# Joining the first stage and moving the head rotation of the second attention into its passes

### What is the reference?

```python
x = L0_attn_hidden_states                       # (2, 1024, 512) float32
x = x + L0_attn(layernorm(x))                   # gated delta rule, 6 heads of 64
x = x + L0_ffn(layernorm(x))
x = x + L1_attn(layernorm(x))                   # softmax attention, 16 heads
x = x + L1_ffn(layernorm(x))

# L0_attn, its front
q, k, v = (silu(causal_depthwise_conv(x @ W.T)) for W in (Wq, Wk, Wv))   # 4 taps
beta = sigmoid(x @ Wb.T)
g = -exp(A_log) * softplus(x @ Wa.T + dt_bias)
gate = x @ Wg.T                                 # used as silu(gate) behind the scan
# scan over t: S = S*exp(g); u = beta*(v - k S); S = S + k u; o = q S

# L1_attn
q = ((x @ wq_d) @ wq_u).reshape(b, s, 16, 16); k = ((x @ wkv_d) @ wk_u).reshape(b, s, 16, 16)
v = ((x @ wkv_d) @ wv_u).reshape(b, s, 16, 32)
q = q*cos + rotate_half(q)*sin; k = k*cos + rotate_half(k)*sin
out = softmax(q k^T / 4) v @ wo
```

### What was edited?

The front becomes one stage, `project_front`: normalisation and the gate's product run tile by tile, with tokens loaded inside it, then the decays' small chain, then the convolution, whose taps, SiLU and store are done for each of the two sequences by itself. In `delta_rule` the output weights are loaded behind the first chunks and split later, and the decays of chunk 0 are made ahead of its keys. In `softmax_heads` two passes are rotated before the first head; during each of the first six passes every head also projects, rotates, splits and stores a quarter (256 columns) of the pass two further on. Eight plain DMAs of 16 rows (and the one of the zero row) fill a head's two stacks in place of four with a repeated source; the loop over passes is written out.

```diff
...
+def project_front(nc, stream, ident, mask, hidden, ident_in, masks_in, w_qkv, conv_w, w_gate, head_rows, qkv, beta, decay):
...
+            load_tokens(0)
+            sp.dma_start(ident[:], ident_in).then_inc(ident_arrived, 16)
+            sp.dma_start(gate_w[:], w_gate.rearrange("k p n -> p k n")).then_inc(gate_w_in, 16)
+            load_tokens(1)
+            sp.dma_start(gate_rows[:], head_rows.partition_broadcast(P)).then_inc(gate_rows_in, 16)
+            load_tokens(2)
             for q in range(3):
-                sp.sem_inc(stored[q], 16)
+                for b in range(BATCH):
+                    sp.sem_inc(stored[q][b], 16)
                 sp.dma_start(w32[q][:], w_qkv[0, q]).then_inc(arrived_w[q], 16)
+            load_tokens(3)
+            sp.dma_start(taps[:], conv_w.rearrange("p i t -> p (i t)")).then_inc(taps_arrived, 16)
+            sp.dma_start(mask[:], masks_in).then_inc(masks_arrived, 16)
...
+                    sp.wait_ge(silu_done, BATCH * n + b + 1)
+                    sp.dma_start(qkv[CT * q + tile][:, b * SEQ:(b + 1) * SEQ], rows[q][:, b, :]).then_inc(stored[q][b], 16)
...
+            high(0)
+            act.wait_ge(gate_w_in, 16)
+            act.copy(gate_hi[:], gate_w[:]).then_inc(gate_hi_done, 1)
+            high(1)
+            for i in range(TILES):
+                if i + 2 < TILES:
+                    high(i + 2)
+                gate(i)
+                if i == TILES // 2:
+                    high_weights(0, 0)
+
+            act.preload_act_table_set("natural_log_exp_and_others")
+            act.wait_ge(gate_rows_in, 16)
+            act.activation(rate[:], gate_rows[:, KEY + HEADS0:], ACT.Exp).then_inc(act_step, 1)
+            act.wait_ge(logits_done, TILES)
+            act.activation(beta[:], logits[:, :, 0:HEADS0], ACT.Exp, scale=-1.0).then_inc(act_step, 1)
+            act.wait_ge(dve_step, 2)
+            act.activation(soft[:], soft[:], ACT.Exp, scale=-1.0).then_inc(act_step, 1)
+            act.wait_ge(dve_step, 3)
+            act.activation(soft[:], soft[:], ACT.Ln).then_inc(act_step, 1)
+            act.preload_act_table(ACT.Silu)
...
+                    for b in range(BATCH):
+                        dve.wait_ge(copied, 4 * n + 2 * b + 6)
+                        dve.wait_ge(stored[q][b], 16 * tile + 16)
+                        row = rows[q][:, b, :]
+                        for i in range(CONV):
+                            at = 3 * CONV * tile + CONV * q + i
+                            tap = taps[:, bass.ds(at, 1)]
+                            src = padded[:, q, b, i:i + SEQ]
+                            if i == 0:
+                                dve.tensor_scalar(row, src, tap, None, ALU.mult).then_inc(taps_done, 1)
+                            else:
+                                dve.wait_ge(taps_done, 8 * n + 4 * b + 24 + i)
+                                dve.scalar_tensor_tensor(out=row, in0=src, scalar=tap, in1=row,
+                                                         op0=ALU.mult, op1=ALU.add).then_inc(taps_done, 1)
...
+            for i in range(SUB):
+                stats(i)
+            moments_of(0)
+            scale(0)
+            scale(1)
+            low(0)
+            dve.wait_ge(gate_hi_done, 1)
+            dve.tensor_tensor(gate_lo[:], gate_w[:], gate_hi[:].bitcast(F32), ALU.subtract).then_inc(gate_lo_done, 1)
+            for i in range(TILES):
+                if i + 2 < TILES:
+                    scale(i + 2)
+                if i:
+                    low(i)
+                if i < 2:
+                    for j in range(2):
+                        stats(SUB + 2 * i + j)
+                elif i + 6 < TILES:
+                    stats(i + 6)
+                if i in (1, 5, 9):
+                    moments_of(i // SUB + 1)
+                if i >= 3:
+                    weight(i - 3)
+                if i == TILES // 2 + 1:
+                    low_weights(0, 0)
+            for i in range(TILES - 3, TILES):
+                weight(i)
+            dve.wait_ge(logits_done, TILES)
...
+            turn(0)
+            turn(1)
+            for i in range(TILES):
+                if i + 2 < TILES:
+                    turn(i + 2)
+                gate(i)
...
+        D_BANKS = ((4, 5, 2), (1, 6, 7))
...
-            sp.dma_start(w32, w_out.rearrange("(k p) n -> p k n", p=P)).then_inc(arrived, 16)
...
             load(0)
+            start_base(0)
             load(1)
-            start_base(0)
             start_base(1)
+            sp.dma_start(w32, w_out.rearrange("(k p) n -> p k n", p=P)).then_inc(arrived, 16)
...
-            pe.wait_ge(w_lo_done, 1)
...
             sum_decays()
+            decays_between(0)
             for c in range(2):
                 turn_queries(c)
                 turn_keys_values(c)
-                decays_between(c)
+                if c:
+                    decays_between(c)
                 keys_by_keys(c)
...
+            decay_columns(0)
             exponents()
-            decay_columns(0)
+            exponent_of_decays(0)
             for c in range(2):
                 square_queries(c)
                 square_keys(c)
                 norm_logs(c)
-                exponent_of_decays(c)
+                if c:
+                    exponent_of_decays(c)
                 decay_columns(c + 1)
                 copy_queries(c)
+            act.wait_ge(arrived, 16)
+            act.copy(w_hi[:], w32).then_inc(w_hi_done, 1)
+            act.wait_ge(w_lo_done, 1)
...
+            for n in range(PASSES):
+                body(n, n == 0, n == PASSES - 1)
...
-                for first, dst, which, copies in ((0, q_stack[j], 0, 0), (0, q_stack[j], 1, 0),
-                                                  (LATENT, k_stack[j], 0, P * SEQ), (LATENT, k_stack[j], 1, P * SEQ)):
-                    at = rotated[n, 0 if copies else which, first + HALF * j:first + HALF * (j + 1), :]
-                    src = bass.AP(tensor=at.tensor, offset=at.offset, ap=[[copies, 2], [SEQ, HALF], [1, SEQ]])
-                    rows = slice(which * STACK // 2, (which + 1) * STACK // 2)
-                    sp.dma_start(dst[rows, :].bitcast(F32), src).then_inc(loaded[j], 16)
+                for at in range(4):
+                    rows = slice(HALF * at, HALF * (at + 1))
+                    for first, dst, which in ((0, q_stack[j], at // 2), (LATENT, k_stack[j], at % 2)):
+                        src = rotated[n, which, first + HALF * j:first + HALF * (j + 1), :]
+                        sp.dma_start(dst[rows, :].bitcast(F32), src).then_inc(loaded[j], 16)
...
+            def store_piece(n, j):
+                k, to = QUAD * n + j, n + PREPARED
+                sp.wait_ge(piece_hi_done, k + 1)
+                sp.dma_start(rotated[to, 0][:, piece_cols(j)], piece_hi[:].bitcast(F32)).then_inc(piece_stored[k % 2], 16)
+                sp.wait_ge(piece_lo_done, k + 1)
+                sp.dma_start(rotated[to, 1][:, piece_cols(j)], piece_lo[:].bitcast(F32)).then_inc(piece_stored[k % 2], 16)
+
+            store_prepared(0)
+            sp.wait_ge(stored[0], 32)
+            for j in range(2):
+                sp.wait_ge(zeroed, 2 * j + 2)
+                load(0, j)
+            store_prepared(1)
             place_top(0)
-            for x in range(2):
-                sp.wait_ge(stored[x], STORED)
+            sp.wait_ge(zeroed, 2 * QUAD)
+            for j in range(2, QUAD):
+                load(0, j)
+            sp.wait_ge(stored[1], 32)
             for g in range(HEADS):
+                n, j = divmod(g, QUAD)
                 if g + 1 < HEADS:
                     place_top(g + 1)
-                if g + QUAD < HEADS:
+                if has_piece(n):
+                    store_piece(n, j)
+                if n + 1 < PASSES:
                     sp.wait_ge(b_done, T * (g + 1))
-                    load(g // QUAD + 1, g % QUAD)
+                    if j == 0 and n and not has_piece(n):
+                        wait_stored(sp, QUAD * n - 1)
+                    load(n + 1, j)
...
+                        if t == 2 and has_piece(n):
+                            high_piece(n, j)
...
+            def rotate_piece(n, j):
+                k = QUAD * n + j
+                dve.wait_ge(piece_ps, k + 1)
+                dve.tensor_tensor(piece[:, 0:PIECE], piece[:, 0:PIECE], tables[:, 0, piece_cols(j)], ALU.mult)\
+                   .then_inc(piece_step, 1)
+                if k:
+                    wait_stored(dve, k - 1)
+                dve.tensor_tensor(scaled, piece[:, PIECE:], tables[:, 1, piece_cols(j)], ALU.mult).then_inc(piece_step, 1)
+                dve.wait_ge(piece_step, 3 * k + 2)
+                dve.tensor_tensor(piece[:, 0:PIECE], piece[:, 0:PIECE], scaled, ALU.add).then_inc(piece_step, 1)
+
+            def low_piece(n, j):
+                dve.wait_ge(piece_hi_done, QUAD * n + j + 1)
+                dve.tensor_tensor(piece_lo[:], piece[:, 0:PIECE], piece_hi[:].bitcast(F32),
```

(193 more changed lines are left out.)

154 lines of the change are left out of this document (73 added, 81 removed).

### Where does the old version spend its time?

The page is one execution under the profiler, slowest core; times in us unless marked ns, Lnnn a source line. Parts: engine busy times, 40 slices in busy tenths (PEclk is TensorE's granted clock), DMA queues, the critical chain, the costliest instruction groups (busy, mean ns, idle before and its releaser), DMA issues. The chain is left out here.

```text
span 3127.2 us, 38699 instructions
## 1 busy us (share of the span) xinstructions
PE 2824.0 (90%) x13678; PEld 2330.6 (75%) x13678; DVE 1693.7 (54%) x2466; ACT 1081.3 (35%) x1592; POOL 806.9 (26%) x835
## 2 busy tenths in 40 slices
PE   5955888849999999999999749999999878999998
PEld 4754778748888888888888537878888657888887
DVE  4744667564554455444553556666566354465464
ACT  2332433322121111211111317777777612222221
POOL 0006767400000000000000047888878610000000
PEclk8976889969999999999999879999999999999999
DMA  2322222110010000100000030000000001001001
GB/s 81 114 72 54 56 73 57 40 48 21 20 40 20 20 20 20 40 20 20 20 21 0 26 135 24 30 29 28 27 27 28 14 27 41 27 14 40 3 25 41
DMA packets 86058, 114.35 MB, mean 37 GB/s; under 512 B 42512, under 2 KB 62992, under 8 KB 83152
## 3 DMA queue, kind: packets, MB, share of 16 engines
q1 hardware_dynamic: 85968, 113.18, 11.6%
HBM read 86.16 MB, written 26.74 MB: 36 GB/s over the span
## 5 line engine op out<-in xcount | busy, mean ns | idle before, releaser
L1845 POOL TENSOR_TENSOR att_p_lo<-att_probs,att_p_hi 128x768 fp32r<-128x768 f32 x256 | 467.0, 1836 | 120.5 <-ACT att_p_hi L1910 117.1
L1984 DVE TENSOR_REDUCE att_top<-att_q_scores 128x1 f32<-128x1024 f32 x250 | 305.8, 1223 | 223.0 <-PE att_q_scores L2072 215.8
L297 DVE TENSOR_TENSOR fp_hidden<-fp_gelu,fp_up 128x512 f32<-128x512 f32 x128 | 88.0, 688 | 447.6 <-PE fp_up L75 384.8
L1921 ACT ACTIVATE att_probs<-att_k_scores 128x1024 f32<-128x1024 f32 x256 | 262.6, 1026 | 133.9 <-PE att_k_scores L2088 129.9
L1606 POOL MEMSET lat_power<- 128x16 f32 x1 | 0.1, 111 | 1077.8 <-POOLq L52 1077.8
L286 DVE TENSOR_TENSOR k_stream<-k_stream,fp_down 128x512 f32<-128x512 f32 x256 | 175.5, 686 | 91.0 <-PE fp_down L75 87.4
L347 ACT ACTIVATE fp_gelu<-fp_gate 128x512 f32<-128x512 f32 x128 | 76.2, 595 | 421.8 <-PE fp_gate L75 420.8
L2072 PE MATMUL att_q_scores<-att_k_stack,att_q_stack 128*128 128x512 f32 x500 | 189.4, 460 | 28.3 <-DMA att_q_stack<-att_k_stack 14.4
L73 PE MATMUL fp_gate<-f_feat_hi,fp_w_hi 128*128 128x512 f32 x512 | 200.0, 391 | 13.3 <-DVE fp_w_lo L266 13.3
L1910 ACT CAST att_p_hi<-att_probs 128x768 fp32r<-128x768 f32 x256 | 211.5, 826 | 0.0
L74 PE MATMUL fp_gate<-f_feat_lo,fp_w_hi 128*128 128x512 f32 x512 | 199.8, 390 | 0.0
(11 more groups left out here) (343 smaller groups left out, 6502.5 us busy)
## 6 DMA issues: line engine op xcount, KB each, us to landing
f_words<-codes SPq DMA_DIRECT2D x16, 768.0 KB
f_scale<-scales SPq DMA_DIRECT2D x16, 768.0 KB
f_staged<-w_sparse SPq DMA_DIRECT2D x12, 1024.0 KB, 4.8
qkv<-pc_rows SPq DMA_DIRECT2D x9, 1024.0 KB, 4.4
dr_raw<-qkv SPq DMA_DIRECT2D x16, 576.0 KB, 6.2
att_q_stack<-rotated SPq DMA_DIRECT2D x64, 128.0 KB
att_k_stack<-rotated SPq DMA_DIRECT2D x64, 128.0 KB
k_stream<-hidden SPq DMA_DIRECT2D x4, 1024.0 KB, 9.0
```

The costliest lines, as they stand in the source:

```text
L1845: pool.tensor_tensor(p_lo[:, buffer, :], probs[:, slot, 0:SPLIT], p_hi[:, buffer, :].bitcast(F32), ALU.subtract).then_inc(lo_done, 1)
L1921: act.activation(probs[:, t, :], k_scores[:], ACT.Exp).then_inc(exp_done, 1)
L1984: dve.tensor_reduce(top[buffer][:, STACK + t:STACK + t + 1], scores[:], AX.XY, ALU.max, negate=True).then_inc(max_done, 1)
```

### How long did it take before?

| what | value |
|---|---|
| time, median of three | 3130.51 us |
| the profiled execution: its own time, its span | 3129.02 us, 3127.2 us |
| busy: PE, DVE, ACT, POOL | 2824.0, 1693.7, 1081.3, 806.9 us |
| granted TensorE clock, mean | 0.947 |
| `project_conv`, first instruction | 43.3 us from the start |
| `delta_rule`, first instruction | 217.6 us |
| `softmax_heads`, first instruction | 1797.4 us |
| PE busy from 180 to 290 us | 67.4 of 110 us |
| PE busy from 1797 to 1900 us | 60.4 of 103 us |

### Faster or slower?

Faster: a run takes 2.3% less time than it did.

The changed kernel takes 3055.5 us (median of four, 3052.4 to 3056.75), beside 3126.85 us for the kernel before (median of four). The ratio is 0.9772, with a 95% interval of 0.9750 to 0.9793: it is faster by 71 us, where the prediction had 73.

A forecast was written before the change was run, and what follows sets the result against it. It took the front as bound by stages standing behind one another and the attention's passes by PE. Terms -44 (front), -7 (delta_rule), -42 (attention's start), +17 and +3 (passes) sum to -73 us, so 3057 us, range 3032 to 3086.

The forecast's parts named there:

- The front: Before delta_rule: joined stages take 14 + 48 + 101 + 11 = 174 us until delta_rule starts, 44 less.
- delta_rule's new order: In delta_rule: PE no longer waits for output weights and first decays overlap the keys' load, 7 us less.
- The attention's start: In softmax_heads before the low halves of probabilities: about 42 us instead of 84 (15 rotation, 9 loads, 18 maxima and exponentials).
- The passes: In softmax_heads' PE-bound passes: 17 us more for matmuls, 6 more for delayed maxima, 3 less for the loop.
- TensorE's matmuls: In the passes: six matmuls of 256 columns in 24 heads cost 0.7 us a head, 17 us in all.
- maxima that VectorE delays: In the passes: some of VectorE's 1.6 us extra work a head lands ahead of a maximum PE needs, 6 us more.
- the written-out loop: In softmax_heads: the loop over passes written out takes 3 us off.
- The strongest case against a gain: Rotation and nine DMA issues stall 32 heads by 3 us, front at 5 us a tile: 3135 us; same 0.03, slower 0.03.

### Why the prediction came out right in its sum, and which steps missed

The kernel became faster by 71 us (3126.85 to 3055.5; forecast 73). The main cause is that TensorE no longer stands idle around stages that wait for one another: its busy time is 2824.0 us before and 2822.7 after, its idle time 303 and 232 us. Joining the first attention's front gives 46 us in the profile, and with that part alone the kernel took 3081.6 us against 3126.0, 44.5 less. The second attention's start gives 42 us and its passes give 22 of them back, both by the profiles.

**The front: forecast 44 us less, measured 46.3.** The forecast was 14 us until the first gate product, 48 for the gate, 101 for the convolution and 11 for the tail. Measured are 17.7, 43.4, 100.4 and 10.0: the first product comes 3.7 us later than forecast, with the split of the gate's weights (1.8 us on VectorE at 14.6 us) ahead of it, and a tile takes 2.6 us instead of 3. TensorE is busy for 143 of the 144 us from 17.7 to 161.5. Before, it did 36 us of gate products by themselves behind a stretch of 21 us in which it was nearly idle. The convolution's first product now starts at 61.1 us instead of 51.7, when all gate products are done. The forecast named TensorE's waits alone. They carry 38 us (63.0 us idle up to delta_rule before, 25.3 after); the other 9 are TensorE's busy time, 154.8 and 146.2 us for the same 688 matmuls, as the mean granted clock of the stretch rose from 0.89 to 0.99.

**delta_rule's new order: forecast 7 us, and this step is not borne out by the whole time.** The stage's first work comes sooner, as reasoned: the first state update is 113.9 us after the stage's start instead of 119.0. The profiled pair has 7.9 us by the end of the stage, but that size is not the order's alone. Four profiled kernels with the new order, of identical code in this stage, took 425.0, 426.0, 429.0 and 432.5 us for it, at mean granted clocks of 0.87, 0.85, 0.84 and 0.83; two with the old order took 433.9 and 435.2 us, at 0.84 and 0.85. So the new order is shorter in every profile, by 1.4 to 10.2 us, and at like clocks by 5 to 9. The difference within one code goes with the granted clock: a chunk of the recurrence took 42.4 us at 1.00 and 48.4 at 0.86. But adding the new order to the joined front gave 3084.75 us against 3081.56 for the front alone, with overlapping intervals. What is shown is 3 to 6 us at the first update (113.9 to 115.8 us in the four, 119.0 and 119.8 in the two); what of it reaches the whole time stays open. The Trainium skill, in "TensorE: Matmul & The Clock Gate" (Part 1: The HAM clock gate), says that the array's clock goes between 1.2 and 2.4 GHz by how busy the engine has lately been. This case's traces agree: the mean granted clock is 0.61 while TensorE waits from 155 to 177 us in the kernel before, and 1.00 where it is busy throughout. The chunks, in which TensorE is busy for 37 to 43 of 42 to 48 us, go between the two levels. The same page of the Trainium skill (A second HAM failure mode: psum-queue depth-cycling) tells of a kernel whose short idle stretches make the clock swing. The chunks' 0.86 to 1.00 in one code look the same, but no run here changed their idle stretches.

**The attention's start: forecast 42 us less, measured 42.1.** It went from 83.8 us before the first low half of probabilities to 41.7. The total is luck in part, as two of its three terms missed and offset one another. Rotation took 13.6 us (two passes are rotated by 1758.8 us; 15 forecast). The first loads took 4.0 us, as the first score begins at 1762.8 (9 forecast). Maxima and first exponentials took 24.1 us (18 forecast): the eight maxima end at 1774.0, and the first exponential starts only at 1782.7, behind the turning and loading of the row of maxima. Of the loads one part was not foreseen: before, the first head's were issued until 1816.4 us and its first score began at 1826.7, so TensorE waited 14.4 us for them; now they are issued until 1761.0, and it waited 10.3 us. The form of the DMAs changed and the stores of the second pass now stand behind the loads instead of ahead of them, and no run parts the two.

**The passes: forecast 20 us more, measured 21.6, with all three terms off.** The forecast was 17 us for TensorE's matmuls, 6 for maxima that VectorE delays and 3 less for the written-out loop. From the first low half of probabilities to the split of the output weights the kernel before took 611.0 us. The changed kernel without its pieces took 615.8, with the pieces' matmuls alone 630.8, and whole 632.5.

- The matmuls carry 15.0 us. Their price of 0.7 us a head was right: with them alone a head took 19.66 us, without them 18.96. But the first two of the 24 heads with a piece do not show it.
- The rest of the pieces' work carries 1.7 us and not 6: 0.05 us a head (19.71 against 19.66), and the first head, 33.4 us to the first reciprocal against 31.6, at granted clocks of 0.94 and 0.99.
- The written-out loop was put at 3 us less. Instead 4.9 us more remain without any piece, 1.9 of them in the first head (31.7 us against 29.7). That head took 31.8 us at a granted clock of 0.90 and 29.7 at 1.00 with the attention of before, and the 31.7 here were at 0.90, so they need not belong to the change. The other 2.9 us belong to the new stack loads, the loop or the difference between launches, and no run parts these. There was little for the loop to win: TensorE's pauses of over 0.1 us behind the first head sum to 0.9 us in the kernel before.

**What was not in the sum:** the unchanged layers between the attentions took 1.9 us more in the profiled launch. Over six profiled launches of this unchanged code they took 1145.2 to 1147.6 us.

The mechanism was right for the front, for the attention's start and for the price of the matmuls. That the sum came out within 2 us is luck beyond that, since the misses offset one another: in the profiles the front gained 2 us more than forecast and delta_rule 1, against 2 more lost in the passes and 2 in the unchanged layers. The strongest case against a gain, a front at 5 us a tile and 3 us more in each head, failed on both counts: 2.6 us a tile, and 0.8 us more in 24 heads. Its sum was also off: 32 heads at 3 us are 96 us, and with 12 us less for such a front, 7 for delta_rule and 42 for the start this gives about 3165 us and not 3135.

### What carries over to other kernels?

Where two stages wait for different engines and a barrier stands between them, run their tiles in turn: 36 us of gate products fitted in front of the convolution, which starts only 9 us later for it (61.1 us instead of 51.7), since the normalisation and the staging had left TensorE idle. Work moved out of a start into a loop that TensorE bounds costs its TensorE time nearly in full and little else: here 15.0 us of matmuls and 1.7 us for the rest. Price it by the matmuls (six of 256 columns, 0.70 us), and set it against the whole start that it removes. A gain of a few us in a stage whose granted clock differs between launches of the same code has to be measured over many launches; one pair of profiles would have put it at 7.9 us, where four launches of the whole kernel show none.

### What did the runs show of the hardware?

- One chunk of the recurrence, with the same 293 or 294 matmuls, took 42.4 us at a mean granted clock of 1.00 and 48.4 us at 0.86. Over the whole stage the same code took 425.0 us at 0.87, with TensorE busy for 335.8 us, and 432.5 us at 0.83, with TensorE busy for 348.9.
- Up to the recurrence the same 688 matmuls kept TensorE busy for 154.8 us at a mean granted clock of 0.89, with 63.0 us idle, and for 146.2 us at 0.99, with 25.3 us idle.
- Nine DMA issues in place of five a head cost little: SyncE's queue spends some 4 us of each 19 on them, and heads without pieces took 18.96 us against 18.88 to 18.99 before, but for four that took 19.3.
- A matmul of 256 columns in a TensorE-bound stream costs 0.117 us (0.70 us for six), half of what one of 512 columns costs (11.2 us for 48).
